# Overlapping field windows laid out in DRAM, one matmul group in plain fp32, and buffer rings over three steps

## The chip, the cores and the metric

The kernel runs on one core of a Trainium2 chip. The metric is the device time in microseconds (us) of one execution; three runs of the kernel before gave 551.37, 551.6 and 552.82, median 551.6. The profile is of one further execution of 551.59 us.

## The reference

A recommendation model. For each of 512 samples, 32 ids pick one row of 16 floats from 32 tables, `e[b, f, 16]`. Three layers of a compressed interaction network follow, each

```python
z = (x0[:, :, None, :] * h[:, None, :, :]).reshape(B, F * G, E)   # all products of a field and a row of h
y = relu(einsum('oc,bce->boe', W[i], z) + b[i][None, :, None])    # 128 outputs
# layers 0 and 1: half of y is kept, the other half is the next h (64 rows); layer 2: all kept
```

with `x0 = h = e` in layer 0 (32 x 32 products) and 32 x 64 products in layers 1 and 2. The kept rows are summed over the 16 lanes (256 features), joined with 16 dense ones, and go through an MLP 272 -> 512 -> 256 -> 1. Everything is fp32.

## The kernel before

**Tiling.** The batch goes in 16 chunks of 32 samples; a chunk has 32 x 16 = 512 columns, one bank of PSUM. A contraction over 2048 products is cut into T = 16 tiles of 128 rows, taken two at a time as 8 *groups* (`NG`), each 128 x 1024 elements. Row p of tile t holds (field `f12[p, t]`) x (row p % 64 of h), so the field rows must lie in SBUF in `x_rot[:, k, t, :]`, in a different rotation for each tile, k being the slot of the chunk (3 slots). Layer 0 needs, by symmetry, only 4 full tiles and a fifth on 32 rows (`SHIFT16`, weights `w0d_sb`), which multiplies with `x_still`, the fields unrotated.

**Data path.** POOL (GpSimd) adds table offsets to the ids (`number_rows`) and gathers a chunk in 8 indirect DMAs (`look_up`) into `emb`. SP stores `emb` to a DRAM scratch (`store`, three copies of the 32 fields), and loads it back as `x_still` and in 32 pieces as `x_rot` (`load`: two tiles, 32 partitions, 128 KB each).

**Arithmetic.** DVE (VectorE) multiplies (`make`). A group is of one of three kinds (`KINDS`). P: plain, the product goes to `prod` and PE (TensorE) multiplies in fp32 (two records of a pass for each matmul, two matmuls a group). S and D: split, ACT (ScalarE) rounds the product to fp32r (`round_high`), POOL (S) or DVE (D) subtracts to get the rest (`take_low`, tiles `low_S`, `low_D`), and PE does three one-pass matmuls a tile: high x w_high, low x w_high, high x w_low. A step has 4 P, 8 S and 4 D groups.

**Order.** Every engine has its own instruction list and waits on semaphores. `over_steps` runs 17 steps, steps 0 and 1 and the last three written out, the others in a loop of three. In step s PE does layer 1 of chunk s, layer 0 of chunk s + 1, layer 2 of chunk s - 1 (`layer`, `layer0`); `USE` is PE's order of the groups. DVE does the same with layer 1's products, layer 0's products, layer 2's. POOL: number rows, four subtractions, eight gathers, four subtractions. Buffers are rings: `slot` gives the place of a group, `last_user` what must have been used before it is overwritten. The number of groups per step is a multiple of the ring's size, so a group has the same place in each step. On SP, chunk c waits for PE's layer 0 of c - 1, then for its own gather, stores, waits for the store, and loads. In step 1 POOL gathers nothing; in step 0 it gathers chunk 3, from step 2 on chunk s + 2.

## Time and profile before

| | us |
|---|---|
| median of three runs | 551.6 |
| the profiled execution | 551.59 |
| its span | 549.8 |
| PE busy | 503.2 (92%) |
| DVE busy | 440.8 (80%) |
| POOL busy | 429.1 (78%) |
| ACT busy | 288.5 (52%) |
| queue of SP's DMAs, share of 16 engines | 56.7% |
| DMA, mean | 145 GB/s |
| x_rot<-scratch issues | 508 of 128.0 KB, 8 of 64.0 KB |

Busy is the sum of the durations of an engine's instructions, overlaps counted once; on PE neighbouring matmuls overlap, so the distance between starts tells what one costs. Time in brackets behind a row is what the engine stood idle before it, with what ended the wait. The names `side` and `y` are PSUM banks: layer 1 of a step writes `side`, layer 2 writes `y`; layer 0 writes `side` too. Weights of layer 0 show as `w_sb`.

### The profile page before, as it was taken

The numbers are of one execution on the slowest core, as the hardware profiler recorded it, in microseconds if no ns is written. First come the engines' busy times: TensorE is split into PE (matmuls) and PEld (weight loads), VectorE is DVE, ScalarE is ACT, GpSimd is POOL, SyncE is SP. The second block draws the span as 40 slices with busy tenths as digits, with TensorE's granted clock in tenths as the row PEclk, the third lists the DMA queues.
The fourth block names the chain that finished last, engine by engine and source line by source line (L and its number), as shares of the span: only waits on it lengthen the run. The fifth ranks groups of instructions, "written<-read, shape, count | busy, mean of one in ns | idle before, by whom it ended". The sixth has DMA issues, their size and how long they took to land.

```text
span 549.8 us, 6737 instructions
## 1 busy us (share of the span) xinstructions
PE 503.2 (92%) x1674; PEld 315.3 (57%) x1674; DVE 440.8 (80%) x407; ACT 288.5 (52%) x329; POOL 429.1 (78%) x276
## 2 busy tenths in 40 slices
PE   0486849999999999999999999999999999999997
PEld 0134425666657575757575656566666657574666
DVE  0255457999899979998999999998989898984650
ACT  2033153747484837575665647474747483834531
POOL 6877343889898999989898989898989896752550
PEclk9987787999999999999999999999999999999996
DMA  6579591574939292939585776758493939200000
GB/s 201 126 214 258 139 261 35 130 216 82 251 79 263 55 260 66 261 78 219 124 200 136 170 167 168 175 137 206 109 234 80 255 75 261 92 4 0 1 0 0
DMA packets 55621, 79.54 MB, mean 145 GB/s; under 512 B 11123, under 2 KB 19987, under 8 KB 55478
## 3 DMA queue, kind: packets, MB, share of 16 engines
q1 hardware_dynamic: 51510, 78.31, 56.7%
q0 software_dynamic: 4096, 1.06, 1.8%
q8 instruction: 6, 0.10, 0.1%
q14 instruction: 9, 0.07, 0.0%
HBM read 76.18 MB, written 3.15 MB: 144 GB/s over the span
## 4 chain that ended last, share of the span: by engine, by line
POOL 41%; PE 21%; issue 20%; DMA 9%; SPq 8%; ACT 1%; POOLq 0%; DVE 0%
POOL low_S L403 24%; POOL emb L393 16%; SPq L315 6%; DMA scratch<-emb 5%; DMA emb<-in_tables,rows_sb 3%; PE y L716 2%; PE y L726 2%; PE side L716 2%; PE y L728 2%; PE y L727 2%; PE side L789 2%; SPq L299 2%; PE side L726 1%; PE side L728 1%; PE side L727 1%
## 5 line engine op out<-in xcount | busy, mean ns | idle before, releaser
L403 POOL TENSOR_TENSOR low_S<-rough,high_S 128x1024 fp32r<-128x1024 f32 x128 | 302.7, 2394 | 63.3 <-ACT high_S L599 63.1
L599 ACT ACTIVATE high_S<-rough 128x1024 fp32r<-128x1024 f32 x128 | 134.3, 1056 | 42.6 <-DVE rough L486 39.5
L393 POOL DMA_INDIRECT emb<-in_tables,rows_sb x128 | 123.9, 968 | 37.0 <-issue 36.0
L494 DVE TENSOR_TENSOR low_D<-rough_d,high_D 128x1024 fp32r<-128x1024 f32 x64 | 78.3, 1223 | 29.9 <-ACT high_D L599 29.4
L486 DVE TENSOR_TENSOR rough<-x_rot,side 128x1024 f32<-128x1024 f32 x64 | 77.7, 1213 | 13.6 <-ACT side L568 11.0
L599 ACT ACTIVATE high_D<-rough_d 128x1024 fp32r<-128x1024 f32 x64 | 65.8, 1028 | 32.7 <-PE side L728 23.2
L486 DVE TENSOR_TENSOR rough<-x_rot,h 128x1024 f32<-128x1024 f32 x64 | 77.8, 1215 | 1.7 <-ACT h L568 1.3
L688 PE MATMUL side<-prod,w_sb 128*128 128x512 f32 x128 | 62.0, 629 | 6.8 <-DVE prod L465 6.8
L726 PE MATMUL side<-high_S,w_high 128*128 128x512 f32 x120 | 59.8, 498 | 7.7 <-POOL low_S L403 7.7
L716 PE MATMUL y<-prod,wp_sb 128*128 128x512 f32 x136 | 65.7, 605 | 0.3 <-DVE prod L486 0.3
L568 ACT ACTIVATE kept<-side,cb_sb 64x512 f32<-64x512 f32 x31 | 21.2, 683 | 79.9 <-PE side L728 79.5
L726 PE MATMUL y<-high_S,w_high 128*128 128x512 f32 x136 | 55.7, 410 | 6.8 <-POOL low_S L403 6.8
L716 PE MATMUL side<-prod,wp_sb 128*128 128x512 f32 x120 | 58.0, 607 | 0.0
L727 PE MATMUL y<-low_S,w_high 128*128 128x512 f32 x136 | 53.7, 395 | 0.0
L728 PE MATMUL y<-high_S,w_low 128*128 128x512 f32 x136 | 53.6, 394 | 0.0
L728 PE MATMUL side<-high_S,w_low 128*128 128x512 f32 x120 | 47.5, 396 | 0.0
L727 PE MATMUL side<-low_S,w_high 128*128 128x512 f32 x120 | 47.3, 394 | 0.0
L688 PEld LDWEIGHTS side<-prod,w_sb 128*128 128x128 f32 x128 | 25.5, 202 | 35.2 <-issue 28.6
L726 PE MATMUL y<-high_D,w_high 128*128 128x512 f32 x68 | 40.2, 591 | 3.2 <-DVE low_D L494 3.2
L716 PEld LDWEIGHTS y<-prod,wp_sb 128*128 128x128 f32 x136 | 24.2, 189 | 31.8 <-issue 29.8
L465 DVE TENSOR_TENSOR prod<-x_rot,side 128x1024 f32<-128x1024 f32 x30 | 35.2, 1215 | 7.4 <-ACT side L607 7.4
L486 DVE TENSOR_TENSOR prod<-x_rot,h 128x1024 f32<-128x1024 f32 x32 | 38.8, 1213 | 1.8 <-PE side L716 1.8
(66 smaller groups left out, 683.1 us busy)
## 6 DMA issues: line engine op xcount, KB each, us to landing
x_rot<-scratch SPq DMA_DIRECT2D x508, 128.0 KB, 5.1
x_still<-scratch SPq DMA_DIRECT2D x16, 256.0 KB
scratch<-emb SPq DMA_DIRECT2D x48, 64.0 KB
emb<-in_tables,rows_sb POOLq DMA_INDIRECT x128
x_rot<-in_w_split SPq DMA_DIRECT2D x1, 1536.0 KB, 9.0
x_rot<-in_top SPq DMA_DIRECT2D x2, 512.0 KB
wp_sb<-in_w_plain SPq DMA_DIRECT2D x1, 512.0 KB, 9.7
x_rot<-scratch SPq DMA_DIRECT2D x8, 64.0 KB, 5.0
```

What stands on the lines that cost most here:

```text
L315: sp.dma_start(x_rot[F * q:F * q + F, k, t:t + n, :], windows(c, S0[q] + 2 * t, n)).then_inc(done, 16)
L393: nc.gpsimd.indirect_dma_start(out=emb[:, k, j, :], out_offset=None, in_=tables, in_offset=bass.IndirectOffsetOnAxis(ap=rows_sb[:, k, j:j ...
L403: nc.gpsimd.tensor_tensor(low["S"][:, at, :, :], rough[:, slot("rough S", layer, g), :, :], high["S"][:, at, :, :].bitcast(F32), ALU.subtr ...
L465: nc.vector.tensor_tensor(prod[:, slot("P", -1, g), :, :], x_rot[:, k, GT * g:GT * g + GT, :], twice(near), ALU.mult).then_inc(s_made0, 1)
L486: nc.vector.tensor_tensor(dst, x_rot[:, (k - layer) % SLOTS, GT * g:GT * g + GT, :], twice(h[layer][:, :]), ALU.mult).then_inc(s_made[laye ...
L494: nc.vector.tensor_tensor(low["D"][:, at, :, :], rough_d[:, :, :], high["D"][:, at, :, :].bitcast(F32), ALU.subtract).then_inc(s_low["D"][ ...
L599: nc.scalar.activation(high[kind][:, slot(f"parts {kind}", layer, g), :, :], src, ACT.Copy).then_inc(s_high[layer], 1)
L688: mm = nc.tensor.matmul(y[0][:, :], w0_sb[:, GT * g + t, :], prod[:, slot("P", -1, g), t, :], start=g == 0 and t == 0, stop=False)
L716: mm = nc.tensor.matmul(total, wp_sb[:, OF["P"].index((l, g)), t, :], prod[:, slot("P", l, g), t, :], start=start and t == 0, stop=stop an ...
L726: nc.tensor.matmul(total, w_hi, hi, start=start and t == 0, stop=False)
L727: nc.tensor.matmul(total, w_hi, lo, start=False, stop=False)
L728: mm = nc.tensor.matmul(total, w_lo, hi, start=False, stop=stop and t == GT - 1)
```

## The change

**Scratch and loads.** The scratch of a chunk holds nine blocks of 16 field rows (144 rows instead of 96), blocks 0 and 1 of the fields in the order `[0, 1, 1, 0, 1, 0, 0, 1, 0]`. Partition p now reads rows p + t0 to p + t1 in one run, so `load` is one DMA over 128 partitions. `x_still` comes in four DMAs of 32 partitions, from rows 0, 39, 0, 40. The store is three DMAs, each over 128 or 64 partitions; the ids are laid out so that partition 4f + q holds field f.

**Layer 0.** The fifth tile uses all 128 rows; its weights are `w0_sb[:, T0]`.

**Layer 2.** Group 7 is P instead of S, so a step has 5 P, 7 S and 4 D groups, and `USE` of layer 2 changes. The rings of 3 (P) and 4 (S) then do not divide the number per step, and `slot` counts over three steps.

**Order of gathers and stores.** POOL gathers chunk s + 3 in every step. SP stores chunk c + 1 after chunk c's loads. Six steps are written out at the end instead of three.

```diff
-S0 = [0, 8, 1, 9]
-TD, QD = 4, 1
-REPS = 3
+HALF = F // 2
+BLOCKS = [0, 1, 1, 0, 1, 0, 0, 1, 0]
+ROWS = HALF * len(BLOCKS)
+FIELD = [HALF * BLOCKS[row // HALF] + row % HALF for row in range(ROWS)]
+STILL = [0, 39, 0, 40]
-KINDS = ["SPSDSSDP", "SPDSPSDS"]
+KINDS = ["SPSDSSDP", "SPDSPSDP"]
-USE = [[1, 0, 3, 2, 4, 7, 5, 6], [1, 2, 0, 3, 4, 6, 5, 7]]
+USE = [[1, 0, 3, 2, 4, 7, 5, 6], [1, 2, 0, 4, 3, 7, 6, 5]]
...
-def slot(buf, layer, g):
-    return TAKEN[buf[-1]].index((layer, g)) % RING[buf]
+def slot(buf, k, layer, g):
+    return (len(TAKEN[buf[-1]]) * (k % SLOTS) + TAKEN[buf[-1]].index((layer, g))) % RING[buf]
...
         def windows(c, row, tiles):
-            v = scratch[c, row:row + F, :]
-            return bass.AP(v.tensor, v.offset, [[C, F], [2 * C, tiles], [1, C]])
+            v = scratch[c, row:row + 1, :]
+            return bass.AP(v.tensor, v.offset, [[C, P], [1, tiles * C]])
+        def blocks(c, first, apart, times, parts):
+            v = scratch[c, HALF * first:HALF * first + 1, :]
+            return bass.AP(v.tensor, v.offset, [[C // Q, parts], [HALF * apart * C, times], [1, C // Q]])
...
-                for rep in reps:
-                    sp.dma_start(scratch[c, F * rep:F * rep + F, :].rearrange("r (q n) -> q r n", q=Q),
-                                 emb[:, k, :, :].rearrange("p j e -> p (j e)")).then_inc(done, 16)
+                for part, first, times in ((slice(0, P), 0, 3), (slice(0, G), 5, 2), (slice(G, P), 2, 1)):
+                    n = part.stop - part.start
+                    sp.dma_start(blocks(c, first, 3, times, n),
+                                 rows[part, :, :].to_broadcast([n, times, JC * E])).then_inc(s_store, 16)
...
+            def load_still(c, done):
+                for q in range(Q):
+                    sp.dma_start(x_still[F * q:F * q + F, :], scratch[c, STILL[q]:STILL[q] + F, :]).then_inc(done, 16)
             def load(c, k, t0, t1, done):
-                for t in range(t0, t1, GT):
-                    for q in (0, 2, 1, 3):
-                        n = min(GT, t1 - t)
-                        sp.dma_start(x_rot[F * q:F * q + F, k, t:t + n, :],
-                                     windows(c, S0[q] + 2 * t, n)).then_inc(done, 16)
+                sp.dma_start(x_rot[:, k, t0:t1, :].rearrange("p t n -> p (t n)"),
+                             windows(c, t0, t1 - t0)).then_inc(done, 16)
+            def fetch(c, k):
+                sp.wait_ge(s_store, stored(c))
+                sp.wait_ge(s_made[1], made(c - SLOTS, 1, PART // GT - 1))
+                load(c, k, 0, PART, s_x[k][0])
+                sp.wait_ge(s_used[-1], NG0 * c)
+                load_still(c, s_x[k][0])
+                sp.wait_ge(s_made[1], made(c - SLOTS, 1, NG - 1))
+                load(c, k, PART, T, s_x[k][1])
...
-                    sp.wait_ge(s_used[-1], NG0 * (i * SLOTS + k))
-                    store_all(i * SLOTS + k, i, k)
-                    fetch(i * SLOTS + k, i, k, 0, True)
-                    fetch(i * SLOTS + k, i, k, 1, True)
+                    fetch(i * SLOTS + k, k)
+                    store(i * SLOTS + k + 1, i + (k + 1) // SLOTS, (k + 1) % SLOTS)
...
-                ahead = 3 if edge == 0 else 2 if edge is None else 0
-                k2 = (k + ahead) % SLOTS
+                c, ahead = s + SLOTS, edge is None or edge + SLOTS < CHUNKS
...
-                nc.vector.tensor_tensor(x_still[SHIFT16, :], x_rot[SHIFT16, k, TD, :], near[SHIFT16, :],
-                                        ALU.mult).then_inc(s_made0, 1)
+                nc.vector.tensor_tensor(x_still[:, :], x_rot[:, k, T0, :], near, ALU.mult).then_inc(s_made0, 1)
...
-                nc.tensor.matmul(y[0][:, :], w0d_sb[SHIFT16, :], x_still[SHIFT16, :],
+                nc.tensor.matmul(y[0][:, :], w0_sb[:, T0, :], x_still[:, :],
                                  start=False, stop=True).then_inc(s_used[-1], 1)
```

In the middle of layer 2 in a step of the loop, TensorE's rows before (y2 is the bank of layer 2; the rows begin at the end of group S 0, then come S 3 and the plain group 4):

```order
L728 MATMUL y2<-high_S,w_low 128x512
L722 REGISTER_ALU
L726 MATMUL y2<-high_S,w_high 128x512 [waits s_lowS2]
L727 MATMUL y2<-low_S,w_high 128x512
L728 MATMUL y2<-high_S,w_low 128x512
L726 MATMUL y2<-high_S,w_high 128x512
L727 MATMUL y2<-low_S,w_high 128x512
L728 MATMUL y2<-high_S,w_low 128x512
L714 REGISTER_ALU
L716 MATMUL y2<-prod,wp_sb 128x512 [waits s_made2]
L716 MATMUL y2<-prod,wp_sb 128x512
```

and now:

```order
L712 MATMUL y2<-high_S,w_low 128x512
L698 REGISTER_ALU
L700 MATMUL y2<-prod,wp_sb 128x512 [waits s_made2]
L700 MATMUL y2<-prod,wp_sb 128x512
L706 REGISTER_ALU
L710 MATMUL y2<-high_S,w_high 128x512 [waits s_lowS2]
L711 MATMUL y2<-low_S,w_high 128x512
L712 MATMUL y2<-high_S,w_low 128x512
L710 MATMUL y2<-high_S,w_high 128x512
L711 MATMUL y2<-low_S,w_high 128x512
L712 MATMUL y2<-high_S,w_low 128x512
```

The plain group 4 (two rows of `prod,wp_sb`) has moved from behind S 3 to ahead of it.

GpSimd's rows of steps 0 and 1 before (s_high1 are products of layer 1, s_high2 of layer 2):

```order
L387 TENSOR_TENSOR rows_sb<-ids_sb 128x8 [waits s_store3,s_store]
L403 TENSOR_TENSOR low_S<-rough,high_S 128x1024 [waits s_high1] x3
L403 TENSOR_TENSOR low_S<-rough,high_S 128x1024 [waits s_high1,s_rows]
L393 DMA emb<-in_tables,rows_sb 128x16 x8
L403 TENSOR_TENSOR low_S<-rough,high_S 128x1024 [waits s_high1] x4
L403 TENSOR_TENSOR low_S<-rough,high_S 128x1024 [waits s_high2] x4
```

and now:

```order
L376 TENSOR_TENSOR rows_sb<-ids_sb 128x8 [waits s_store]
L392 TENSOR_TENSOR low_S<-rough,high_S 128x1024 [waits s_high1] x3
L392 TENSOR_TENSOR low_S<-rough,high_S 128x1024 [waits s_high1,s_rows]
L382 DMA emb<-in_tables,rows_sb 128x16 x8
L376 TENSOR_TENSOR rows_sb<-ids_sb 128x8 [waits s_store]
L392 TENSOR_TENSOR low_S<-rough,high_S 128x1024 [waits s_high1] x3
L392 TENSOR_TENSOR low_S<-rough,high_S 128x1024 [waits s_high1,s_rows]
L382 DMA emb<-in_tables,rows_sb 128x16 x8
L392 TENSOR_TENSOR low_S<-rough,high_S 128x1024 [waits s_high2] x3
```

Step 1 has got a numbering of rows and eight gathers between its layer-1 and layer-2 subtractions, and three layer-2 subtractions in place of four.

SyncE's queue at the start before, from the first store to the end of chunk 0's loads:

```order
L299 DMA scratch<-emb 4x32x128 [waits s_gather0]
L299 DMA scratch<-emb 4x32x128
L333 DMA x_still<-scratch 128x1x512 [waits s_store]
L315 DMA x_rot<-scratch 32x2x512 x8
L315 DMA x_rot<-scratch 32x512 x4
L315 DMA x_rot<-scratch 32x2x512 x4
L315 DMA x_rot<-scratch 32x512 x4
L299 DMA scratch<-emb 4x32x128
L299 DMA scratch<-emb 4x32x128 [waits s_gather1]
L299 DMA scratch<-emb 4x32x128 x2
L315 DMA x_rot<-scratch 32x2x512 [waits s_store3]
L315 DMA x_rot<-scratch 32x2x512 x15
```

and now:

```order
L296 DMA scratch<-emb 128x3x128 [waits s_gather0]
L296 DMA scratch<-emb 64x2x128
L296 DMA scratch<-emb 64x128
L306 DMA x_rot<-scratch 128x1024 [waits s_store]
L302 DMA x_still<-scratch 32x512 x4
L306 DMA x_rot<-scratch 128x1536 x2
L306 DMA x_rot<-scratch 128x4096
L296 DMA scratch<-emb 128x3x128 [waits s_gather1]
```

The last sixteen issues of chunk 0's loads stood behind the wait for chunk 1's gather; now one issue stands for them, ahead of it.

## Rows read from the trace of the kernel before

**Rows 1.** The page's head and its chain of waits by line.

```profile
span 549.8 us, 6737 instructions
POOL low_S L403 24%; POOL emb L393 16%; SPq L315 6%; DMA scratch<-emb 5%; DMA emb<-in_tables,rows_sb 3%; PE y L716 2%; PE y L726 2%; PE side L716 2%; PE y L728 2%; PE y L727 2%; PE side L789 2%; SPq L299 2%; PE side L726 1%; PE side L728 1%; PE side L727 1%
```

**Rows 2.** Timeline of PE: start, busy us, engine, line, operation; starts of steps 2, 14, 15, and layer 2.

```profile
108.40 1.88 PE L716 MATMUL side<-prod,wp_sb 128*128 128x512 f32 x4
...
455.13 1.88 PE L716 MATMUL side<-prod,wp_sb 128*128 128x512 f32 x4
...
477.35 1.88 PE L716 MATMUL y<-prod,wp_sb 128*128 128x512 f32 x4
...
483.20 1.88 PE L716 MATMUL side<-prod,wp_sb 128*128 128x512 f32 x4
```

**Rows 3.** Timeline of POOL, one steady step.

```profile
221.23 9.48 POOL L403 TENSOR_TENSOR low_S<-rough,high_S 128x1024 fp32r<-128x1024 f32 x4
230.86 0.96 POOL L393 DMA_INDIRECT emb<-in_tables,rows_sb  x1 [0.16 <-issue]
...
240.57 9.44 POOL L403 TENSOR_TENSOR low_S<-rough,high_S 128x1024 fp32r<-128x1024 f32 x4
```

**Rows 4.** Timelines of PE and its weight loads (PEld), layer 0 in one step.

```profile
206.60 3.59 PE L688 MATMUL side<-prod,w_sb 128*128 128x512 f32 x8
210.12 1.12 PE L692 MATMUL side<-x_still,w0d_sb 32*128 32x512 f32 x2
211.17 1.98 PE L716 MATMUL y<-prod,wp_sb 128*128 128x512 f32 x4
...
216.49 0.50 PE L726 MATMUL y<-high_S,w_high 128*128 128x512 f32 x1 [0.56 <-POOL low_S L403]
...
208.31 0.19 PEld L688 LDWEIGHTS side<-prod,w_sb 128*128 128x128 f32 x1 [0.24 <-issue]
208.74 0.19 PEld L688 LDWEIGHTS side<-prod,w_sb 128*128 128x128 f32 x1 [0.24 <-issue]
```

**Rows 5.** Windows: one steady step, busy of each engine, clock, DMA share, GB/s.

```profile
250.00:278.90 28.90, 28.33 (x100) 18.17 (x99) 26.77 (x26) 17.16 (x21) 26.59 (x18) 1.00 0.71 165
```

**Rows 6.** Timeline of SP's DMA issues, the start.

```profile
14.48 1.31 SPq L299 DMA_DIRECT2D scratch<-emb  x2
18.40 0.61 SPq L333 DMA_DIRECT2D x_still<-scratch  x1
19.05 9.48 SPq L315 DMA_DIRECT2D x_rot<-scratch  x20
```

**Rows 7.** Timeline of DVE: first products of layers 0 and 1.

```profile
27.14 1.23 DVE L465 TENSOR_TENSOR prod<-x_rot,x_still 128x1024 f32<-128x1024 f32 x1 [8.86 <-DMA x_rot<-scratch]
...
36.28 1.22 DVE L486 TENSOR_TENSOR rough<-x_rot,side 128x1024 f32<-128x1024 f32 x1 [3.84 <-ACT side L568]
```

**Rows 8.** Timeline of POOL, subtractions of steps 0 and 1.

```profile
38.67 4.70 POOL L403 TENSOR_TENSOR low_S<-rough,high_S 128x1024 fp32r<-128x1024 f32 x2 [2.15 <-ACT high_S L599]
...
67.80 4.73 POOL L403 TENSOR_TENSOR low_S<-rough,high_S 128x1024 fp32r<-128x1024 f32 x2 [7.27 <-ACT high_S L599]
80.70 4.69 POOL L403 TENSOR_TENSOR low_S<-rough,high_S 128x1024 fp32r<-128x1024 f32 x2 [8.17 <-ACT high_S L599]
94.06 4.69 POOL L403 TENSOR_TENSOR low_S<-rough,high_S 128x1024 fp32r<-128x1024 f32 x2 [8.67 <-ACT high_S L599]
```

**Rows 9.** Windows: the weights' loads, then 32-row loads of a steady step.

```profile
6.00:11.00 5.00, 0.00 (x0) 0.00 (x0) 0.53 (x1) 0.00 (x0) 3.78 (x5) 1.00 0.87 337
219.00:235.00 16.00, 16.00 (x63) 11.47 (x62) 15.33 (x15) 7.87 (x9) 14.93 (x10) 1.00 0.96 251
```

**Rows 10.** Window behind a stall of PE in step 1.

```profile
79.00:89.00 10.00, 5.89 (x11) 3.49 (x11) 8.33 (x8) 4.14 (x5) 4.69 (x2) 0.50 0.55 142
```

More of the change, by code:

```diff
@@ L48 @@
 CHUNKS = B // BC
-S0 = [0, 8, 1, 9]
 T = F * G // P
 T0 = 4
-TD, QD = 4, 1
-REPS = 3
+HALF = F // 2
+BLOCKS = [0, 1, 1, 0, 1, 0, 0, 1, 0]
+ROWS = HALF * len(BLOCKS)
+FIELD = [HALF * BLOCKS[row // HALF] + row % HALF for row in range(ROWS)]
+assert all({*FIELD[p:p + T], *FIELD[p + G:p + G + T]} == {*range(F)} for p in range(G))
+STILL = [0, 39, 0, 40]
 GT = 2
@@ L96, in kind_of, with last_user @@
     return KINDS[layer][g]
-def slot(buf, layer, g):
-    return TAKEN[buf[-1]].index((layer, g)) % RING[buf]
-def last_user(buf, s, edge, layer, g):
-    order, ring = TAKEN[buf[-1]], RING[buf]
+def slot(buf, k, layer, g):
+    return (len(TAKEN[buf[-1]]) * (k % SLOTS) + TAKEN[buf[-1]].index((layer, g))) % RING[buf]
+def last_user(buf, s, k, edge, layer, g):
+    order = TAKEN[buf[-1]]
     n = order.index((layer, g))
     while True:
-        n -= ring
+        n -= 1
         back, (l, j) = -(n // len(order)), order[n % len(order)]
+        if slot(buf, k - back, l, j) != slot(buf, k, layer, g):
+            continue
         if edge is None or 0 <= edge - back - l < CHUNKS:
@@ L241, in over_steps @@
                 step(s, 0, s, s)
-            with eng.Fori(0, (STEPS - 5) // SLOTS) as j:
+            with eng.Fori(0, (STEPS - 8) // SLOTS) as j:
                 for s in range(2, 2 + SLOTS):
                     step(j * SLOTS + s, j + s // SLOTS, s % SLOTS, None)
-            for s in range(STEPS - 3, STEPS):
+            for s in range(STEPS - 6, STEPS):
                 step(s, s // SLOTS, s % SLOTS, s)
@@ L332, in _ @@
+            store(0, 0, 0)
             sp.wait_ge(s_store, stored(0))
-            sp.dma_start(x_still[:, :], still(0)).then_inc(s_start[0], 16)
             load(0, 0, 0, GT, s_start[0])
+            load_still(0, s_start[0])
             load(0, 0, GT, T0 + 1, s_start[1])
             load(0, 0, T0 + 1, PART_0, s_x[0][0])
-            store(0, 0, range(2, REPS), s_store3)
-            sp.wait_ge(s_gather[1], 16 * JC)
-            store(1, 1)
-            sp.wait_ge(s_store3, 16)
             load(0, 0, PART_0, T, s_x[0][1])
+            store(1, 0, 1)
@@ L345, in _ @@
             sp.wait_ge(s_store, stored(1))
+            load(1, 1, 0, PART, s_x[1][0])
             sp.wait_ge(s_used[-1], NG0)
-            fetch(1, 0, 1, 0, False)
-            fetch(1, 0, 1, 1, False)
-            store_all(2, 0, 2)
+            load_still(1, s_x[1][0])
+            load(1, 1, PART, T, s_x[1][1])
+            store(2, 0, 2)
+            sp.wait_ge(s_store, stored(2))
+            load(2, 2, 0, PART, s_x[2][0])
+            sp.wait_ge(s_wlow, 1)
+            load(2, 2, PART, T, s_x[2][1])
@@ L679, in _, with layer0 @@
         def _(pe):
-            def layer0(c, first):
+            def layer0(c, k, first):
                 if not first:
@@ L844 @@
     p = np.arange(P)
-    shift = np.array(S0)[p // F][:, None] + 2 * np.arange(T)[None, :]
-    f12 = (shift + (p % F)[:, None]) % F
+    field = np.array(FIELD)
+    f12 = field[p[:, None] + np.arange(T)[None, :]]
     pair12 = f12 * G + (p % G)[:, None]
-    r0 = (p % F)[:, None] + 0 * f12[:, :T0]
-    w0 = a["L0_rec_W0"].T
+    r0 = field[np.array(STILL)[p // F] + p % F][:, None] + 0 * f12[:, :T0 + 1]
+    f0 = f12[:, :T0 + 1]
+    lower, upper = np.minimum(r0, f0), np.maximum(r0, f0)
+    pairs, first = np.unique(lower * F + upper, return_index=True)
+    assert len(pairs) == F * (F + 1) // 2
+    none = np.full(r0.size, F * F)
+    at_a, at_b = none.copy(), none.copy()
+    at_a[first] = pairs
+    at_b[first] = np.where((lower == upper).ravel()[first], F * F, (upper * F + lower).ravel()[first])
+    w0 = np.concatenate([a["L0_rec_W0"].T, np.zeros((1, O), np.float32)])
     w1 = np.roll(a["L0_rec_W1"], G, axis=0).T
```

155 lines of the change are left out of this document (62 added, 93 removed).

## The prediction

> **What bounds the kernel now.** I read the windows first, then the timelines of POOL and PE over one steady step, then the first 105 us. The chain of waits [rows 1] already names two stretches of work: POOL's low_S and its gathers, with the stores and loads (DMA, SPq) behind the gathers. A step is what PE does from one first group of layer 1 to the next. From step 2 (108.40) to step 14 (455.13) there are 12 steps of (455.13 - 108.40) / 12 = 28.89 us; step 14, in which POOL gathers nothing, takes 483.20 - 455.13 = 28.07 us [rows 2]. That difference is the steady bound: POOL runs four subtractions (9.48 us), eight gathers (230.86 to 240.57, 9.71) and four subtractions (9.44) with nothing between, 28.9 us with the row numbers [rows 3]. PE has 0.6 to 0.8 us of slack: its one stall is on low_S, 0.56 us as recorded [rows 4], and in a window of a step it is busy 28.33 of 28.90, DVE 26.77 [rows 5]. So POOL binds by a hair and PE is next, at 28.07.
>
> The start is another matter. PE begins step 2 at 108.40, though steps 0 and 1 hold only 1.5 steps of work. DVE's first product waits 8.86 us for DMA and starts at 27.14; the first product of layer 1 starts at 36.28 [rows 7]. POOL stands idle for 2.15, 7.27, 8.17 and 8.67 us before subtractions of steps 0 and 1 [rows 8], since the products come late. Chunk 0's loads are issued at 0.47 us each (20 in 9.48 us), and the first store takes from 14.48 to 18.40 to be seen [rows 6].
>
> **The change, part by part.** *One group S to P.* POOL does 7 subtractions a step instead of 8: 28.9 - 9.48/4 = 26.5 us. PE pays: a plain pass of 512 columns is 0.43 us (208.31 to 208.74 [rows 4]), a plain group 4 passes, 1.72. The stretch 477.35 to 483.20 holds one plain and three split groups, so a split one is (5.85 - 1.72) / 3 = 1.38. The swap costs PE 0.34. DVE makes the same 16 products; ACT rounds one fewer.
>
> *The ninth tile over 128 rows.* The two passes on 32 rows start at 210.12 and the next group at 211.17: from the first pass of layer 0 (206.60) to there 4.57 us for 10 passes that would be 4.30, and the following group (1.98 busy against 1.88 of the same group in step 14) gives 0.10 more [rows 2, 4]. With the same weight shape as its neighbours I expect -0.37 (bounds: 0, if it is not the shape, and -0.5). PE's step becomes 28.07 + 0.34 - 0.37 = 28.04 (28.07 to 28.4 if less comes back). DVE's product for it covers 128 rows of the same 512 elements: a DVE instruction goes by elements per row, so 0; were it dearer, DVE has 2 us of room [rows 5].
>
> *PE order and rings.* In layer 2 the plain group 4 goes ahead of S 3, and P 7 and D 6 ahead of S 5. With PE's step starting at 0, PE wants the three S of layer 2 at 19.0, 22.1 and 26.6. POOL's last S of layer 1 can be rounded only when PE has used S 5 of the step before (28.0), so POOL subtracts it until about 31.5 (3.5 of the next), gathers to 13.4, and delivers at 15.8, 18.2, 20.5: 3 us early or more. The D chain is tighter: layer 1's first D can be rounded after PE has used D 6 (26.6), comes at about 28.9, wanted at 31.1: 2.2 us of slack. The plain ring holds 3 for 7 users; its nearest reuse has over 2 us. So I take PE as the steady bound: 12 x (28.89 - 28.04) = 10.2 us (7 to 12).
>
> *Loads and stores.* A chunk's 33 issues of loads become 6; nothing waits for the gather of the same chunk any more, as its store is issued a chunk ahead. The bytes of the loads stay 4.2 MB, and wide rows moved at 337 GB/s (the weights, 6 to 11 us) against 251 for 32-row pieces [rows 9]; a chunk takes 13 to 17 us of a 28 us step, hidden. Stores grow from 192 to 288 KB: 1 us, hidden. In steady state this part is worth 0, since the loads hold up nothing there but ACT's copy of x_still.
>
> In the start it is worth much. Stores seen at about 18.3 as before (three issues for two). Then 512 KB and 256 KB over all 128 partitions in five issues of 0.5 us: 768 KB at 337 to 251 GB/s is 2.3 to 3.1 us beside the issues, plus 1.5 us of latency: first product at 22.5 to 24 instead of 27.14. PE's warm-up matmuls then hide none of it; h for layer 1 is there at 31 to 32 instead of 36.28. Chunk 0 is issued by 22.5 and in by 33 to 37; chunk 1 follows at once instead of behind the store of chunk 1 and the rest of chunk 0.
>
> POOL then paces: its first 24 gathers end at 38.67 - 2.15 = 36.5 whatever is done. From there without a gap: 4 subtractions (9.5) to 46.0; gather of chunk 3 (9.9) to 55.9; 4 subtractions to 65.4; gather of chunk 4, which now lies in step 1 where before there was none, to 75.3; first S of layer 2 at 77.7. PE still has 2 plain and 4 split groups of step 1 to do, 2 x 1.72 + 4 x 1.38 = 9.0: step 2 begins at 86.7. I add 3.3 for one spell at half clock (7 us, as those before) and late inputs: 90, against 108.40, so 18.4 saved (bounds: 21.7, and 5, if only the first product's 4 to 5 us arrive).
>
> The Trainium skill (DMA: Bandwidth & Descriptors, Rules for kernel authors) says that an outermost dimension below 16, such as a leading zero-stride broadcast of 4 copies, keeps a DMA on at most that many engines. By that rule the old x_still load and the old stores ran on 4 of 16, which fits the 8.86 us that DVE waits for 768 KB, and the first product comes at 22.5; without it at 26, some 1.5 us later in h, and the sum is 1 us less good.
>
> *The end.* From step 14 on: +0.34 in three layer-2 stages, -0.37 once: +0.7. The last chain of the scores is untouched. The first sum of w0 runs under the gathers, 0. The longer unrolled part costs fetches that I put at 0.
>
> **Sum.** Span 549.8 - 18.4 - 10.2 + 0.7 = 521.9; around the span lie 551.59 - 549.8 = 1.8 us: 523.7. The profiled run equals the median of the runs (551.6), so no correction. About 5% faster.
>
> **Rivals.** *A, the start gains only a part.* After its stall on low_S PE ran 79 to 89 us at 0.50 of its clock [rows 10], 1.2 GHz. If that holds through the POOL-paced start, the 20 us before step 2 cost 10 more, step 2 begins at 100, and the time is 534. For it: PE is again fed in pieces there. Against: the stalls left are 1 to 5 us, and a split group at half clock (2.7 us) is only slightly longer than a subtraction. The skill (TensorE: Matmul & The Clock Gate, Part 1) states that the throttled state is the default and activity lifts it; by that rule 534 is possible, and the row agrees.
>
> *B, the steady step stays near 28.7.* The D chain's 2.2 us, ACT's order or the DVE queue behind take_low hold PE up by 0.6 a step: 12 x 0.6 = 7 more, 531. For it: DVE has only 2 us of idle time a step. Against: step 14 ran at 28.07 with the same DVE work.
>
> *C, the loads become the bound: slower.* 128 partitions read overlapping windows of the same 144 rows at once. If this brings the rate below 148 GB/s, 4.46 MB take over 30.2 us, 2.1 more than PE's step, and in 13 steps the whole gain of 28 us is gone. At 140 GB/s it is 31.9 us a step: 13 x 3.8 = 50, so 573. Against: the old windows overlapped too and reached 251 [rows 9].
>
> *D, nothing moves.* POOL and PE both stay where they are and the start is held by something the trace does not show: 550 to 552. The 0.3% that a measurement of this kernel can tell is 1.7 us.
>
> **Chances.** Forecast 0.63, A 0.17, B 0.12, C 0.05, D 0.03. The forecast's own range, from step 2 at 86.7 to 94 and a step of 28.0 to 28.3, is 519 to 530. The range reaches through B and A: 516 to 535. Faster 0.93, same 0.02, slower 0.05.
>
> **What would show it.** PE's step 2 begins near 90, its steps are 28.0 to 28.1 long, and low_S no longer ends a wait of PE in them, while POOL idles about 1.5 us a step waiting for ACT's high_S. DVE's first product is at 22.5 to 24 and POOL has no gap over 3 us between 36 and 86. The last pass pair of layer 0 follows its neighbours at 0.43 us. DMA's share falls from 0.71 [rows 5] to about 0.5. Wrong: a step over 28.5 (then see which of low_D, prod or a DMA ends PE's wait), step 2 later than 94, or DVE waiting for x_rot in steady state.

## The result, and the profile after

The changed kernel takes 548.12 us (median of 4 runs, 547.20 to 548.64) against 552.07 of the kernel before on the same chip (551.37 to 552.82): the ratio is 0.9926, with an interval of 0.9905 to 0.9947. That is 4 us faster where 28 were forecast, and above the forecast's range (519 to 530, and 516 to 535 with its rivals). The profiled execution took 548.38 us, 546.6 of them span.

| | before | after |
|---|---|---|
| span of the profiled execution, us | 549.8 | 546.6 |
| start of step 2 on PE, us | 108.40 | 95.01 |
| steps 2 to 14 (12 steps), us | 346.7 | 353.4 |
| from step 14 to the end, us | 94.7 | 98.2 |

The first lines of the page of the changed kernel, and of its groups of instructions (line, engine, out<-in, count; busy us and mean ns; idle before them and what ended it):

```profile
span 546.6 us, 5557 instructions
...
PE 502.6 (92%) x1642; PEld 314.3 (57%) x1642; DVE 437.7 (80%) x405; ACT 271.6 (50%) x313; POOL 393.0 (72%) x260
...
L392 POOL TENSOR_TENSOR low_S<-rough,high_S 128x1024 fp32r<-128x1024 f32 x112 | 265.1, 2395 | 93.6 <-ACT high_S L583 93.1
```

POOL is no longer full on the average: it does 112 subtractions and waits 93.1 us for ACT's high_S ahead of them. That looks like what was wanted. But PE's group that uses POOL's results still waits, and the steps show where. Two windows of one step each (from:to, length; busy us of PE, PEld, DVE, ACT, POOL; granted clock, DMA share, GB/s), steps 5 and 6 of the changed kernel:

```profile
183.30:211.30 28.00, 28.00 (x98) 17.93 (x97) 25.50 (x24) 13.53 (x17) 20.56 (x15) 1.00 0.50 173
211.30:243.60 32.30, 30.24 (x98) 19.12 (x97) 28.42 (x27) 19.47 (x22) 28.39 (x18) 0.95 0.45 152
```

Step 5 is what was forecast: 28.0 us, PE busy in all of it, the DMA share at 0.50 against 0.71 [rows 5]. Step 6 holds the same 98 matmul records and takes 32.3. PE's own timeline has this pattern through the whole loop: steps begin at 95.01, 123.07, 155.30, 183.38, 211.45, 243.69, 271.77, 299.85, 332.07, 360.13, 388.22, 420.39, 448.42 and 476.45. Steps 2, 4, 5, 7, 8, 10, 11 and 13 take 28.03 to 28.09, steps 3, 6, 9 and 12 take 32.17 to 32.24. A table of busy shares shows nothing of this, since it averages over the three steps; the period of three is what has to be explained.

What stands at the start of step 6, on PE, DVE, ACT and POOL (timelines; start, busy us; in brackets the idle time before and what the profile says ended it):

```profile
207.04 1.22 DVE L470 TENSOR_TENSOR rough<-x_rot,side 128x1024 f32<-128x1024 f32 x1 [1.79 <-POOL low_S L392]
...
211.22 0.39 PE L712 MATMUL y<-high_S,w_low 128*128 128x512 f32 x1
211.45 1.88 PE L700 MATMUL side<-prod,wp_sb 128*128 128x512 f32 x4
215.26 0.50 PE L710 MATMUL side<-high_S,w_high 128*128 128x512 f32 x1 [1.94 <-POOL low_S L392]
215.60 0.42 PE L711 MATMUL side<-low_S,w_high 128*128 128x512 f32 x1
215.83 0.62 PE L712 MATMUL side<-high_S,w_low 128*128 128x512 f32 x1
216.25 0.63 PE L710 MATMUL side<-high_S,w_high 128*128 128x512 f32 x1
...
211.72 2.00 ACT L583 ACTIVATE high_S<-rough 128x1024 fp32r<-128x1024 f32 x2 [6.30 <-DVE rough_d L470]
...
212.86 4.70 POOL L392 TENSOR_TENSOR low_S<-rough,high_S 128x1024 fp32r<-128x1024 f32 x2 [5.69 <-ACT high_S L583]
```

The first product of step 6 is ready at 207.04 + 1.22 = 208.26. ACT stands idle and rounds it only at 211.72. The page puts this wait down to DVE's rough_d, which ended at about that time (210.44 + 1.22 = 211.66). But the group that ACT rounds first is not rough_d: it is the S group whose product is 3.4 us old. Another event falls there: PE's last L712 of step 5 starts at 211.22 and step 6 follows it at 211.45. So ACT waits until PE has used the last S group of step 5. High and low part then take 1.1 and 2.4 us more, low_S is there at 215.2, and PE, which has only one plain group to do in the meantime (1.72 us), stands from about 213.2 to 215.26, or 2.1 us (the 1.94 in brackets counts from the modelled end of its last pass).

The slot formula says why. A step has 7 S groups, the count runs over three steps (0 to 20) and the ring has 4 places. Within the 21 each place is reused after four groups. But the last group of the third step has index 20, place 0, and the first of the next step has index 0, place 0 again. At this jump the nearest reuse is one group, not four, and it falls in steps 3, 6, 9, 12 and 15. The plain ring has no jump: its count is a multiple of its 3 places over three steps.

The stall is only half of the 4.15 us by which the step is longer. The passes behind it start 0.42 to 0.43 us apart (216.25, 216.68, 217.10, to 218.81) where they are 0.23 apart from 219.24 on; the window of these microseconds:

```profile
215.00:219.00 4.00, 3.74 (x10) 2.98 (x11) 4.00 (x5) 2.22 (x3) 4.00 (x3) 0.60 0.00 0
219.00:221.00 2.00, 2.00 (x10) 1.60 (x9) 0.88 (x1) 1.02 (x1) 2.00 (x2) 0.94 0.00 0
```

The granted clock is 0.60 here on the mean (1.2 GHz for most of it), after a stall of 2 us, and back at 0.94 in the next window. Stall 2.1 us, and eight to nine passes that each take 0.2 more, 1.7: it is tempting to add these up and call the clock the other half of the price. It is not. What sets the length of this step is POOL, which from 212.86 on works almost without a gap: four subtractions, eight gathers, and then the first subtraction of layer 2, which PE waits for:

```profile
232.14 4.76 POOL L392 TENSOR_TENSOR low_S<-rough,high_S 128x1024 fp32r<-128x1024 f32 x2
...
234.61 0.50 PE L710 MATMUL y<-high_S,w_high 128*128 128x512 f32 x1
```

That subtraction ends at about 234.5 (half of 4.76 behind 232.14), and PE takes it at 234.61, which is 23.16 us into the step. In step 5 PE takes the same product at 202.47, 19.09 into the step. These 4.1 us are the price: POOL's row began late and has no slack before layer 2. Whatever PE does between the first stall and 234.61, standing idle or running slowly, changes nothing; the run of the unedited kernel below has the same long step at full clock.

### The profile page after: what moved, and what is told of

The parts are those of the page before. It is cut to its first block, busy times and chain, and to the rows that moved or that the text cites. A ratio compares the mean times of both kernels' runs of the same rounds, so it can differ in the third digit from the quotient of the medians.

```text
span 546.6 us, 5557 instructions
## 1 busy us (share of the span) xinstructions
PE 502.6 (92%) x1642; PEld 314.3 (57%) x1642; DVE 437.7 (80%) x405; ACT 271.6 (50%) x313; POOL 393.0 (72%) x260
## 4 chain that ended last, share of the span: by engine, by line
POOL 39%; PE 37%; issue 20%; DMA 2%; ACT 1%; DVE 0%; POOLq 0%; SPq 0%; DVEq 0%
POOL low_S L392 21%; POOL emb L382 17%; PE y L700 7%; PE y L710 4%; PE y L712 4%; PE y L711 3%; PE side L672 3%; PE side L700 3%; PE side L710 2%; PE side L712 2%; PE side L711 2%; PE side L773 2%; DMA x_still<-scratch 2%; PE side L676 1%; PE side L740 1%
## 5 line engine op out<-in xcount | busy, mean ns | idle before, releaser
L392 POOL TENSOR_TENSOR low_S<-rough,high_S 128x1024 fp32r<-128x1024 f32 x112 | 265.1, 2395 | 93.6 <-ACT high_S L583 93.1
L583 ACT ACTIVATE high_S<-rough 128x1024 fp32r<-128x1024 f32 x112 | 117.9, 1057 | 76.3 <-DVE rough L470 42.3
L700 PE MATMUL y<-prod,wp_sb 128*128 128x512 f32 x200 | 94.1, 593 | 0.5 <-DVE prod L470 0.5
L583 ACT ACTIVATE high_D<-rough_d 128x1024 fp32r<-128x1024 f32 x64 | 65.6, 1024 | 32.3 <-PE side L712 15.4
L470 DVE TENSOR_TENSOR prod<-x_rot,h 128x1024 f32<-128x1024 f32 x48 | 58.1, 1210 | 2.3 <-PE side L700 2.3
L700 PEld LDWEIGHTS y<-prod,wp_sb 128*128 128x128 f32 x200 | 37.6, 189 | 36.1 <-issue 33.5
L470 DVE TENSOR_TENSOR rough<-x_rot,h 128x1024 f32<-128x1024 f32 x48 | 58.1, 1210 | 0.1
L710 PE MATMUL y<-high_S,w_high 128*128 128x512 f32 x104 | 48.7, 468 | 4.5 <-POOL low_S L392 4.1
L712 PE MATMUL side<-high_S,w_low 128*128 128x512 f32 x120 | 48.8, 407 | 0.0
L712 PE MATMUL y<-high_S,w_low 128*128 128x512 f32 x104 | 41.3, 397 | 0.0
L710 PEld LDWEIGHTS side<-high_S,w_high 128*128 128x128 f32 x120 | 23.5, 196 | 31.0 <-POOL low_S L392 21.0
L711 PE MATMUL y<-low_S,w_high 128*128 128x512 f32 x104 | 41.1, 396 | 0.0
```

The lines of the kernel that those rows point to most:

```text
L392: nc.gpsimd.tensor_tensor(low["S"][:, at, :, :], rough[:, slot("rough S", k, layer, g), :, :], high["S"][:, at, :, :].bitcast(F32), ALU.su ...
L470: nc.vector.tensor_tensor(dst, x_rot[:, (k - layer) % SLOTS, GT * g:GT * g + GT, :], twice(h[layer][:, :]), ALU.mult).then_inc(s_made[laye ...
L583: nc.scalar.activation(high[kind][:, slot(f"parts {kind}", k, layer, g), :, :], src, ACT.Copy).then_inc(s_high[layer], 1)
L700: mm = nc.tensor.matmul(total, wp_sb[:, OF["P"].index((l, g)), t, :], prod[:, slot("P", k, l, g), t, :], start=start and t == 0, stop=stop ...
L710: nc.tensor.matmul(total, w_hi, hi, start=start and t == 0, stop=False)
L711: nc.tensor.matmul(total, w_hi, lo, start=False, stop=False)
```

## The experiments

The runs were made on three chips, on which the kernel before took 547.4 to 547.8 us, not 552; each ratio below is to the kernel before on the run's own chip, and times are not to be compared with the 552.07 and 548.12 above.

The theory: the jump of the S rings costs 4 x 4.15 us in the loop and some 3 in step 15. The rivals: the rough ring (DVE writes, ACT and POOL read) makes it and not that of the parts (ACT and POOL write, PE reads); the wait comes with the new order of layer 2; or the wide loads every third step do it.

**Both S rings without the jump.** Each of the 21 uses has its place in a table, so that any two uses of one place are at least three groups apart, across the jump too.

```diff
+TABLE = [0, 1, 2, 3, 0, 1, 2, 0, 3, 1, 2, 0, 3, 1, 0, 2, 3, 1, 0, 2, 3]
...
 def slot(buf, k, layer, g):
+    if buf in ("rough S", "parts S"):
+        return TABLE[7 * (k % SLOTS) + TAKEN["S"].index((layer, g))]
```

> The changed kernel with one edit: the places of the S groups in the two rings of four (rough, parts) come from a table of 21 entries in which no place is reused before three other groups. My theory: the rings count 21 groups in three steps, 21 is not a multiple of 4, so where the count starts again (steps 3, 6, 9, 12, 15) the first S group of layer 1 gets the place of the last S group of layer 2 of the step before, ACT rounds it only when PE is through with the whole step, and PE then idles for low_S. Then all steps from 2 to 14 are 28.0 to 28.1 us long, the stretch from the first to the second plain group of layer 1 is 7.2 us in every step, and the time is 548.1 - 4 x 4.15 - 2.8 = 528.7 (526 to 531). Rival: the long step in three is due to the loop of three steps (fetching its code, or a DMA that falls on it): then steps 3, 6, 9, 12 stay at 32.2 and the time at 547 to 549.

Measured: 526.18 us, 0.961 of before (0.9589 to 0.9631). Everything else is the changed kernel's. PE's starts of steps 5 to 7, and the windows of the same two steps as above, in this kernel:

```profile
178.57 1.88 PE L705 MATMUL side<-prod,wp_sb 128*128 128x512 f32 x4
...
206.66 1.88 PE L705 MATMUL side<-prod,wp_sb 128*128 128x512 f32 x4
...
234.74 1.88 PE L705 MATMUL side<-prod,wp_sb 128*128 128x512 f32 x4
```

```profile
178.60:206.60 28.00, 28.00 (x97) 17.95 (x96) 26.84 (x25) 16.68 (x19) 24.32 (x17) 1.00 0.50 174
206.60:234.70 28.10, 28.10 (x97) 18.02 (x97) 26.95 (x26) 16.67 (x19) 24.28 (x17) 1.00 0.49 169
```

Step 6 is 28.08 us, like its neighbours, and the clock stays at 1.00. On ACT and POOL the wait has shrunk at the same place:

```profile
201.61 1.06 ACT L588 ACTIVATE high_S<-rough 128x1024 fp32r<-128x1024 f32 x1 [0.99 <-DVE rough L475]
...
202.75 4.74 POOL L397 TENSOR_TENSOR low_S<-rough,high_S 128x1024 fp32r<-128x1024 f32 x2 [0.37 <-ACT high_S L588]
```

ACT now rounds the first S group of step 6 five microseconds ahead of the step (201.61 against 206.66), where the changed kernel did it 0.27 behind its start. The jump is the cause, and its removal is worth about 20 us: half a line of index arithmetic had eaten most of the change. The spans of the two profiled executions differ by more, 546.6 - 523.4 = 23.2: 16.5 in the loop, 2.8 in step 15, 0.6 ahead of step 2, and 3.2 at the very end, where the two were granted different clocks. The last ten microseconds, of the changed kernel and then of this one:

```profile
536.60:546.60 10.00, 7.18 (x30) 5.77 (x28) 0.50 (x2) 0.70 (x2) 0.00 (x0) 0.50 0.00 0
...
513.40:523.40 10.00, 7.25 (x48) 5.75 (x46) 1.18 (x3) 1.38 (x3) 0.00 (x0) 0.93 0.00 0
```

In the same time the second has 48 matmul records instead of 30. The jump has no part in this: the kernel before, which has none, was granted 0.50 in its last ten microseconds too.

**The table for one ring at a time.**

```diff
-    if buf in ("rough S", "parts S"):
+    if buf in ("parts S",):
```

> The changed kernel with the table for the ring of the rounded parts (high, low) only; rough keeps counting modulo 4. If the wait is on PE through the parts (theory), all long steps go and the time is 528 to 531. If it is on POOL through rough (DVE's product waits for the subtraction of the last S group), the long steps stay: 546 to 549.

Measured, one execution: 529.63 us. Every third step takes 29.08 (122.74 to 151.82) instead of 32.2. The other half, the table for `("rough S",)` alone:

> The changed kernel with the table for the ring of rough products only; the parts keep counting modulo 4. Theory: the long steps of 32.2 us stay, time 546 to 549, since ACT still waits for PE's last group. Rival (rough is what waits): 528 to 531.

Measured, one execution: 545.27 us, and the long steps remain (122.28 to 154.51, 32.23). So the ring of the parts carries the price; with the parts cured, the jump that is left in the rough ring costs 1.0 us in each third step. That is what the wait of ACT on PE's last group said: only the parts are read by PE.

**Group 7 of layer 2 split again, all else as changed.** Eight S groups and a ring of 4 have no jump.

```diff
-KINDS = ["SPSDSSDP", "SPDSPSDP"]
+KINDS = ["SPSDSSDP", "SPDSPSDS"]
-USE = [[1, 0, 3, 2, 4, 7, 5, 6], [1, 2, 0, 4, 3, 7, 6, 5]]
+USE = [[1, 0, 3, 2, 4, 7, 5, 6], [1, 2, 0, 3, 4, 6, 5, 7]]
```

> The changed kernel with the kinds and PE's order of layer 2 as before (group 7 is S again, 8 S groups a step); DRAM rows, loads, gathers and the fifth tile stay changed. 24 groups in three steps are a multiple of 4, so the rings do not jump. Theory: POOL binds again at 28.9 us a step, no long steps, step 2 of PE begins at 95 to 98, so 97 + 12 x 28.9 + 94.3 + 1.8 = 540 (538 to 542): the loads' part gains 12, and the group in plain fp32 with its ring costs 8. Rival: if the loads and gathers bring the long steps, they stay and the time is over 550.

Measured: 536.85 us, 0.9805 (0.9775 to 0.9835): 3 us better than expected, as step 2 begins at 94.26. Steps of the loop take 28.95 (94.26, 123.20, 152.11, 181.03), POOL's bound as before [rows 3]: the wide loads themselves neither speed nor slow the steady step. The end of this kernel also prices the fifth tile, since POOL gathers nothing there and PE binds. PE's starts of steps 13 to 15:

```profile
412.62 0.59 PE L700 MATMUL side<-prod,wp_sb 128*128 128x512 f32 x1
...
440.27 1.02 PE L700 MATMUL side<-prod,wp_sb 128*128 128x512 f32 x2
...
467.93 1.02 PE L700 MATMUL side<-prod,wp_sb 128*128 128x512 f32 x2
```

27.65 us a step, against 28.07 of the same kind of step before [rows 2]: the tile over 128 rows gives 0.42.

**The group alone on the kernel before.** The loads, the scratch and the order of the gathers stay as before; group 7 of layer 2 becomes P, with its `USE` and the rings counted over three steps, the jump of the S rings included.

```diff
-KINDS = ["SPSDSSDP", "SPDSPSDS"]
+KINDS = ["SPSDSSDP", "SPDSPSDP"]
...
-    return TAKEN[buf[-1]].index((layer, g)) % RING[buf]
+    return (len(TAKEN[buf[-1]]) * (k % SLOTS) + TAKEN[buf[-1]].index((layer, g))) % RING[buf]
```

> The kernel before with this part of the change alone: group 7 of layer 2 plain, PE's new order in layer 2, rings counted over three steps modulo 4. Loads, stores, gathers and the fifth tile on 32 rows stay as before. Theory: steps of 28.07 + 0.34 = 28.4 us and every third, where the ring jumps, of 32.6: 12 steps take 28.4 x 12 + 4 x 4.15 = 357.5 against 346.7, the tail 3.9 more: slower by 13 to 16 us, ratio 1.025 to 1.03. Rival: the group alone gives what it frees on POOL and the ring costs nothing without the new loads: 12 x 0.5 = 6 us faster, 0.99.

Measured: 561.62 us, 1.024 (1.0174 to 1.0305), slower than before. PE's starts of steps 6 and 7:

```profile
224.68 1.88 PE L717 MATMUL side<-prod,wp_sb 128*128 128x512 f32 x4
...
256.93 1.88 PE L717 MATMUL side<-prod,wp_sb 128*128 128x512 f32 x4
```

They lie 32.25 apart; the ordinary steps take 28.45. The jump needs none of the other parts of the change, so the wide loads are out as its cause. With the table added:

```diff
+TABLE = [0, 1, 2, 3, 0, 1, 2, 0, 3, 1, 2, 0, 3, 1, 0, 2, 3, 1, 0, 2, 3]
...
+    if buf in ("rough S", "parts S"):
+        return TABLE[7 * (k % SLOTS) + TAKEN["S"].index((layer, g))]
```

> The kernel before with group 7 of layer 2 plain, PE's new order, and the table of places for both rings; loads, stores, gathers and the fifth tile on 32 rows as before. Theory: every step 28.07 + 0.34 = 28.41 us, none long: 12 x (28.41 - 28.89) = -5.8, the tail +1.0, the start as before (step 2 at 107 to 108.4): 5 us less, ratio 0.991. Rival: the loads of before, issued behind the gather of the same chunk, hold the faster step back: steps at 28.9, ratio 1.00.

Measured: 543.48 us, 0.9913 (0.9877 to 0.9948). PE's starts of steps 5 and 6:

```profile
190.80 0.59 PE L722 MATMUL side<-prod,wp_sb 128*128 128x512 f32 x1
...
219.24 0.59 PE L722 MATMUL side<-prod,wp_sb 128*128 128x512 f32 x1
```

28.44 us: PE's 28.07 plus 0.37, for the swap of a split group for a plain one (0.34 had been worked out), with the tile still on 32 rows. And 28.45 (the mean of the twelve steps) - 28.07 of the kernel with the whole change and the table gives 0.38 for the tile, a second reading of it.

**The changed kernel once more, unedited, on that chip.**

> The changed kernel itself, unedited, timed on the same chip as the run of the group with the table, so that the gain of the table can be read against it. Expected: 0.9926 of the kernel before as in the result, long steps of 32.2 us at 3, 6, 9, 12; if its ratio comes out near 0.96, chips and not the table made the difference between the runs.

Measured: 546.3 us, 0.996 (0.9924 to 0.9996). The long steps are there as before (122.63 to 154.85, 211.00 to 243.24). The ratio is a little nearer to 1 than the 0.9926 of the first measurement, with intervals that overlap; I take the change to be worth 0.4 to 0.7%. Its profile has a span of 544.0, so against the 523.4 of the kernel with the table the jump costs 20.6.

This execution was granted the full clock through the whole loop, and that settles what the long step pays for. PE's waits and POOL's row in its step 6, and a window behind the stall:

```profile
214.81 0.50 PE L710 MATMUL side<-high_S,w_high 128*128 128x512 f32 x1 [1.94 <-POOL low_S L392]
...
219.55 0.50 PE L710 MATMUL side<-high_S,w_high 128*128 128x512 f32 x1 [0.37 <-POOL low_S L392]
...
234.16 0.50 PE L710 MATMUL y<-high_S,w_high 128*128 128x512 f32 x1 [1.08 <-POOL low_S L392]
...
231.71 4.73 POOL L392 TENSOR_TENSOR low_S<-rough,high_S 128x1024 fp32r<-128x1024 f32 x2
...
215.00:219.00 4.00, 4.00 (x18) 3.11 (x17) 4.00 (x5) 2.81 (x4) 4.00 (x2) 1.00 0.00 0
```

The clock is 1.00 where it was 0.60, 18 passes fit where there were 10, and the step is 32.24 us all the same: PE, no longer slow, waits for POOL at 219.55 and again at 234.16, 23.16 us into the step as before. The kernel with the table for the rough ring alone shows both within one execution: its step 3 has the stall and stays at 1.00, its step 6 has the stall and is granted 0.57 from 214.5 to 218.5, and they take 32.23 and 32.22. Only in step 15, where POOL has no gathers left, do the slow passes cost something: its first two plain groups lie 10.89 apart here, with half clock behind the stall, against 9.98 in the first profile, which had none.

**The start: the copy of x_still ahead of the large load.** In the changed kernel's start SP issues, for chunk 2, its store, then both large loads (4 MB), and only then the four small DMAs of x_still. SP's queue, and what waits (the changed kernel):

```profile
42.49 1.72 SPq L296 DMA_DIRECT2D scratch<-emb  x3
...
49.70 0.82 SPq L306 DMA_DIRECT2D x_rot<-scratch  x2
...
53.52 1.90 SPq L302 DMA_DIRECT2D x_still<-scratch  x4
...
63.66 0.60 ACT L591 ACTIVATE side<-x_still 128x512 f32<-128x512 f32 x1 [3.02 <-DMA x_still<-scratch]
...
67.37 4.71 POOL L392 TENSOR_TENSOR low_S<-rough,high_S 128x1024 fp32r<-128x1024 f32 x2 [4.89 <-ACT high_S L583]
...
69.78 0.80 PE L710 MATMUL side<-high_S,w_high 128*128 128x512 f32 x1 [4.81 <-POOL low_S L392]
```

256 KB, issued from 53.52 to 55.4, end ACT's wait at 63.66, 8 us after the last issue; behind ACT stand DVE's products for the next chunk, ACT's rounding, POOL (4.89) and PE (4.81). On the table's kernel, the wait for x_still's buffer and its four DMAs go ahead of the second large load:

```diff
-            sp.wait_ge(s_wlow, 1)
-            load(2, 2, PART, T, s_x[2][1])
             sp.wait_ge(s_used[-1], NG0 * 2)
             load_still(2, s_x[2][0])
+            sp.wait_ge(s_wlow, 1)
+            load(2, 2, PART, T, s_x[2][1])
```

> The changed kernel with the table of places for both rings, and in the start SP issues x_still of chunk 2 ahead of the second load (2560 KB) of chunk 2 instead of behind it. Theory: ACT's copy of x_still 2 waits for this small DMA behind 4 MB of loads (it lands at 63 us) and holds ACT, POOL and PE (PE idles 4.8 us at 69.8). Issued first it lands at about 57; PE's step 2 begins 3 to 4 us earlier than 94.4, at 90.5 to 91.5, the steps stay at 28.06: 3 to 4 us less than the same kernel without this edit, 0.954 of the kernel before. Rival: the start is bound by POOL's gathers or by PE's clock, and the small DMA's lateness is hidden: no change, 0.961.

Measured: 522.79 us, 0.9538 (0.9476 to 0.9601). The queue, PE's longest stall there and the start of step 2:

```profile
52.88 1.73 SPq L307 DMA_DIRECT2D x_still<-scratch  x4
54.65 0.42 SPq L311 DMA_DIRECT2D x_rot<-scratch  x1
...
66.15 0.50 PE L715 MATMUL side<-high_S,w_high 128*128 128x512 f32 x1 [1.84 <-POOL low_S L397]
...
90.17 1.88 PE L705 MATMUL side<-prod,wp_sb 128*128 128x512 f32 x4
```

The small copies are issued at nearly the same time (52.88 against 53.52), but with one large load less ahead of them. PE's stall falls to 1.84, from 4.81 in the changed kernel and 5.83 in the one with the table, and step 2 begins at 90.17 instead of 94.37: the 90 of the forecast, from which the late x_still had kept the kernel. The spans differ by the same 4 us (523.4 and 519.4). The medians alone would not carry it, as the two ratios' intervals overlap.

**The gathers at the start as before.** On top of this: three chunks ahead at step 0, none in step 1, two ahead after it.

```diff
-                c, ahead = s + SLOTS, edge is None or edge + SLOTS < CHUNKS
+                ahead = 3 if edge == 0 else 0 if edge == 1 or (edge is not None and edge + 2 >= CHUNKS) else 2
+                c, k2 = s + ahead, (k + ahead) % SLOTS
...
-                    look_up(k)
+                    look_up(k2)
```

> As the run with x_still first, and POOL's gathers at the distance of the kernel before: chunk 3 in step 0, none in step 1, chunk s + 2 from step 2 on. Theory: in steady state POOL has room, so the steps stay at 28.06; in step 1 POOL can start the subtractions of layer 2 up to 10 us earlier, but ACT rounds the first of them at about 76, so no more than 1 us is gained: within 1.5 us of the run with x_still first. Rival (the prediction's own chain): POOL's row of 4 subtractions, 8 gathers and the first layer-2 subtraction sets the start of step 2, and taking the gathers out of it gives 4 us or more.

Measured: 519.93 us, 0.9474 (0.9427 to 0.9521), the fastest of all. Step 2 begins at 88.29, 1.9 us earlier, as POOL has no gather to do in step 1; I had allowed 1 us. But the interval overlaps with that of the kernel without this edit, and its profiled execution has the longer span (520.5 against 519.4, with a granted clock of 0.86 against 0.98 from 487 us on; from step 15 to the end 67.0 us against 64.2). Whether the order of gathers is worth anything beyond noise is not settled.

**Loads wide or in pieces.** On the table's kernel, each x_rot load is cut into DMAs of 32 partitions and two tiles; bytes and scratch are unchanged.

```diff
-                sp.dma_start(x_rot[:, k, t0:t1, :].rearrange("p t n -> p (t n)"),
-                             windows(c, t0, t1 - t0)).then_inc(done, 16)
+                for t in range(t0, t1, GT):
+                    n = min(GT, t1 - t)
+                    for q in range(Q):
+                        sp.dma_start(x_rot[F * q:F * q + F, k, t:t + n, :].rearrange("p t n -> p (t n)"),
+                                     windows(c, t, n, q)).then_inc(done, 16)
...
```

> The changed kernel with the table of places for both rings, but x_rot loaded again in 32 issues a chunk of 32 partitions and two tiles (4 KB runs). Rows in DRAM, stores and order on SP stay as changed. Theory: the steady steps stay at 28.06, since a chunk's 15.5 us of issues is hidden; in the start chunk 0's loads are paced by the issues (15 us instead of 9), DVE waits for group 4 and chunk 2's loads come later: step 2 begins at 98 to 100, 4 to 6 us later than 94.4, about 531 (0.970 of the kernel before). Rival: the number of issues is worth nothing and the start was won by the other engines' share in stores and x_still: 526 (0.961).

Measured: 544.7 us, 0.9939 (0.9911 to 0.9966); far above what I expected. The steady steps take 28.07 as with wide loads. The whole loss is in the start:

```profile
62.56 16.30 SPq L318 DMA_DIRECT2D x_rot<-scratch  x32
78.91 1.81 SPq L311 DMA_DIRECT2D x_still<-scratch  x4
...
83.14 0.60 ACT L603 ACTIVATE side<-x_still 128x512 f32<-128x512 f32 x1 [19.11 <-DMA x_still<-scratch]
...
89.26 0.79 PE L722 MATMUL side<-high_S,w_high 128*128 128x512 f32 x1 [20.90 <-POOL low_S L404]
...
114.38 0.59 PE L712 MATMUL side<-prod,wp_sb 128*128 128x512 f32 x1
```

Step 2 begins at 114.38 instead of 94.37, and the spans differ by the same 20.0 us. The 32 pieces cost SP 16.30 us to issue, x_still's four stand behind them, and ACT waits 19.11 for it. Chunk 1's pieces had already been issued until 57.86, so that chunk 2's store went out at 57.90 instead of 42. In this order of the queue, issue time is what the wide loads save, and a small copy at the queue's end is what pays for it. That is read from the trace: the run changes the number of issues, the length of the runs and the partitions of a DMA together, and no run has small pieces with x_still ahead of them.

## Why the prediction was wrong

**The step that failed is "PE order and rings".** It took POOL's last S of layer 1 for the one that reuse makes late, and from there found POOL's S of layer 2 "3 us early or more" and the other chains with over 2 us of slack. It had every place reused four groups later and did not look at the place where the count starts again. In its place the runs show a reuse distance of one group there: the first S of layer 1, and not the last, waits for PE's last S group, POOL starts its row of subtractions and gathers 1.4 us into the step, and its first S of layer 2 comes 23.1 us into the step where the prediction has PE wanting it at 19.0. That is 4.15 us in each of four steps; with 2.8 in step 15 (its first two plain groups lie 9.98 us apart instead of 7.2), 19.4 us in all. The forecast had all twelve steps at 28.04: eight measure 28.03 to 28.09, four 32.2. With the jump gone the twelve take 28.07 on the mean, and 12 x (28.89 - 28.07) gives the 10 us of the sum. The diff spoke of it plainly: an assertion that the number of uses divides by the ring had to go, and a `% SLOTS` came in.

**The start was right in direction and too good in size:** 13.4 us instead of 18.4. The first product:

```profile
24.00 1.23 DVE L450 TENSOR_TENSOR prod<-x_rot,x_still 128x1024 f32<-128x1024 f32 x1 [6.94 <-DMA x_still<-scratch]
...
31.41 1.22 DVE L470 TENSOR_TENSOR rough<-x_rot,side 128x1024 f32<-128x1024 f32 x1 [3.63 <-ACT side L552]
```

24.00 and 31.41 are inside what was forecast (22.5 to 24, 31 to 32). POOL's first subtraction starts at 37.52 for 36.5. The prediction let POOL go on from there "without a gap", and that is the term that failed: POOL loses 0.8 behind chunk 3's gathers (57.76) and 4.89 at 67.37 for x_still of chunk 2, so its first S of layer 2 starts at 81.94 instead of 75.3. From its end PE takes 10.7 to step 2, for 12.3 in the sum. The prediction had counted when the loads begin, not what stands behind them in the queue; that is the term of x_still, worth 4.2 (94.37 to 90.17).

**The order in the queue.** From 37 to 57 us the queue moves 342 GB/s at a DMA share of 0.91, and the small copies issued at 53.52 land last. Over the whole run they are quick; the page's list of DMA issues (count, KB each, median us from issue to landing), of the changed kernel:

```profile
x_rot<-scratch SPq DMA_DIRECT2D x15, 2560.0 KB, 9.1
...
x_still<-scratch SPq DMA_DIRECT2D x64, 64.0 KB, 3.6
scratch<-emb SPq DMA_DIRECT2D x16, 192.0 KB, 8.7
```

The Trainium skill (DMA: Bandwidth & Descriptors, Queues, rings and completion order) says that each DMA engine takes the descriptors of a ring in order. By that rule a small DMA pays for all that was issued ahead of it; the trace agrees, with 8 us behind two large loads here against the median of 3.6. The rule cited in the prediction, on a leading dimension of 4 (the same page, Rules for kernel authors), set 22.5 against 26 for the first product. Measured are 24.00, with four x_still copies of 32 partitions now ending the wait; this lies between the two and settles neither.

**PE's own terms were right.** Swap +0.34: 0.37 to 0.38 in the group alone with the table (28.44 or 28.45 against 28.07). Fifth tile -0.37: 0.42 and 0.38. The weights follow one another at 0.43 us now, as said. DVE's product for that tile takes 0.68 us on 128 rows as it did on 32, and the DMA share of a good step is 0.50.

**The end** was +0.7 in the sum and is +3.5, of which 2.8 are the jump in step 15. Both profiled executions were granted 0.50 in their last ten microseconds, so that the clock of the end drops out of this difference.

**The rivals.** A (the clock in the start) is right in part: the window from 68 to 75, around the end of the stall of 4.81, was granted 0.58. But step 2 began at 95, not 100, and without the stall at 90. B put a steady step at 28.7 from a tight chain on D or DVE. The mean step was 29.45, dearer still, and by another mechanism, reuse at the jump, which belonged among the rivals. C (overlapping windows slow the loads to under 148 GB/s) is refuted by 342 GB/s from 37 to 57 us. D (nothing moves) came nearest in time, and for no reason of its own: three gains and one loss of nearly their size.

The sum in measured terms: -13.4 (start), -9.9 (twelve steps at 28.07), +16.6 (four jumps), +3.5 (end) = -3.2, the difference of the spans.

## What to carry to other kernels

When the users of a ring no longer divide by its places, look at the one spot where the count starts again, not at the distance inside a period: give each use its place in a table and take the least distance around the whole loop. A stall that comes every n-th step has its cause in something with the period n, and a mean over the loop hides it, so list the starts of the steps before reading busy shares. When a step is longer by more than its stall, look for the engine whose row began late and has no slack left, before adding slow passes to idle time: a lower clock costs nothing while another engine sets the pace. And a small copy that an engine waits for goes ahead of megabytes in the queue, not behind them.
